# The attention stage of a two-layer kernel: four units in flight, sums and dot products 512 columns wide in column groups, ffn by signs in fp32r

**Profiler page.** How to read it: one execution, slowest core, us unless ns; L and a number is a source line. 1 busy time by engine, 2 the same in 40 slices (tenths; PEclk the granted TensorE clock), 3 DMA queues, 4 the chain that set the end, 5 groups by cost and what they waited for, 6 DMA issues and landing times. The chain is left out here.

```text
span 11955.0 us, 134021 instructions
## 1 busy us (share of the span) xinstructions
PE 9845.2 (82%) x33444; PEld 4443.4 (37%) x33444; DVE 9508.0 (80%) x9136; ACT 6411.5 (54%) x9994; POOL 8406.4 (70%) x4310
## 2 busy tenths in 40 slices
PE   3888888888888888888888888886899899889897
PEld 1222222222222222222222222222666666666664
DVE  5989999888999999999999998997566555555554
ACT  3776667766667766777667677664222222222221
POOL 3888888888888988888888889886233333333333
PEclk8899999999999999999999999998999999999998
DMA  5333433333333334433443333343000000000000
GB/s 162 91 98 89 108 98 96 90 98 97 99 98 98 92 94 105 102 91 94 99 99 101 95 98 96 91 105 95 14 21 20 19 22 18 22 18 22 19 19 17
DMA packets 517769, 899.93 MB, mean 75 GB/s; under 512 B 63736, under 2 KB 196128, under 8 KB 514720
## 3 DMA queue, kind: packets, MB, share of 16 engines
q1 hardware_dynamic: 516896, 890.04, 29.2%
HBM read 545.87 MB, written 75.50 MB: 52 GB/s over the span
## 5 line engine op out<-in xcount | busy, mean ns | idle before, releaser
L956 POOL TENSOR_TENSOR hc<-h,cq 128x1024 f32<-128x1024 f32 x2048 | 4800.0, 2360 | 779.1 <-DVE h L814 608.6
L704 ACT ACTIVATE dA<-dt,A 128x512 f32<-128x512 f32 x4096 | 2782.0, 687 | 2325.1 <-DVE h L814 2289.3
L814 DVE TENSOR_TENSOR_SCAN h<-dA,state,dbx 128x512 f32<-128x512 f32 x3072 | 3731.6, 1266 | 282.4 <-ACT dA L704 280.3
L564 PE MATMUL yp<-hc,both 128*64 128x512 f32 x8192 | 2249.4, 645 | 962.8 <-POOL hc L956 961.9
L796 DVE TENSOR_TENSOR dbx<-u,bB 128x1024 f32<-128x1024 f32 x1536 | 1871.2, 1218 | 355.3 <-PE bB L554 217.5
L564 PEld LDWEIGHTS yp<-hc,both 128*64 128x64 f32 x8192 | 451.6, 139 | 2538.7 <-POOL hc L956 1650.0
L814 DVE TENSOR_TENSOR_SCAN h<-dA,state,dbp 128x512 f32<-128x512 f32 x1024 | 1255.3, 1267 | 91.2 <-POOL dbp L946 91.2
L946 POOL TENSOR_TENSOR dbp<-u,bq 128x1024 f32<-128x1024 f32 x512 | 1206.6, 2357 | 154.4 <-DVE h L814 92.7
L554 PE MATMUL bB<-dbc,sel 128*128 128x512 f32 x2048 | 1290.7, 715 | 3.3 <-DVE dbx L796 3.3
L1709 POOL TENSOR_TENSOR a_xf<-a_xf,a_rs 128x2048 f32<-128x2048 f32 x32 | 144.6, 4520 | 1137.1 <-ACT a_rs L1395 1137.1
L468 PE MATMUL bP<-xc,w_xp 128*128 128x512 f32 x512 | 370.1, 863 | 485.8 <-ACT xc L660 485.8
(11 more groups left out here) (243 smaller groups left out, 15710.3 us busy)
## 6 DMA issues: line engine op xcount, KB each, us to landing
cq<-cd SPq DMA_DIRECT2D x1024, 256.0 KB, 4.1
bq<-cd SPq DMA_DIRECT2D x1024, 128.0 KB, 4.2
dt<-dt SPq DMA_DIRECT2D x512, 256.0 KB, 4.4
u<-u SPq DMA_DIRECT2D x512, 256.0 KB, 4.8
xs<-in_x_dram SPq DMA_DIRECT2D x16, 2048.0 KB, 8.1
xn<-in_x_dram SPq DMA_DIRECT2D x32, 1024.0 KB, 5.4
xr<-in_x_dram SPq DMA_DIRECT2D x32, 1024.0 KB, 5.4
x<-xr SPq DMA_DIRECT2D x32, 1024.0 KB, 5.7
```

What stands on the lines that cost most here:

```text
L564: ins = mm(yp[m * HALF:(m + 1) * HALF, s % 2, :], k["both"][:, :], hc[s % HR][:, m, :], start=False, stop=(s >= NS - 2))
L704: A(dA[:, m, :], dt2[q][:, s % 2, m, :], ACT.Exp, scale=k["A"][:, s % 2 * NM + m, s // 2:s // 2 + 1]).then_inc(dA_ready, 1)
L814: nc.vector.tensor_tensor_scan(h[s % HR][:, m, :], dA[:, m, :], src[:, m, :], start, ALU.mult, ALU.add).then_inc(scan_done, 1)
L956: tt(hc[s % HR][:, :, :], h[s % HR][:, :, :], cq[part % 2][:, kk % CPAIRS, :].unsqueeze(1).broadcast_to([P, NM, T]), ALU.mult).then_inc(hc ...
```

**Timings so far.**

| what | value |
|---|---|
| time, median of 3 (us) | 11962.42 (11959.52 to 11984.6) |
| profiled execution, its time (us) | 11956.88 |
| its span (us) | 11955.0 |
| mean granted TensorE clock | 0.927 |
| 9,000 to 10,000 us: TensorE busy (us) | 897.74 |
| 9,000 to 10,000 us: VectorE busy (us) | 591.68 |
| 9,000 to 10,000 us: GpSimd busy (us) | 365.90 |
| 9,000 to 10,000 us: ScalarE busy (us) | 211.63 |
| 9,000 to 10,000 us: granted clock | 0.97 |

**Reference program.**

```
t = t + attn(ln(t))            # attn returns query + out
t = t + ffn(ln(t))

attn(query), 8 heads of 64; the "sequence" of a position is the 4 images (n = 4):
  q = sigmoid(query @ Wq + bq);  k = sigmoid(query @ Wk + bk);  v = query @ Wv + bv
  sink_incoming     = 1 / (dot(q + eps, sum(k) + eps) + eps)
  source_outgoing   = 1 / (dot(k + eps, sum(q) + eps) + eps)
  conserved_sink    = dot(q + eps, sum(k * source_outgoing) + eps) + eps
  conserved_source  = clip(dot(k + eps, sum(q * sink_incoming) + eps) + eps, -1, 1)
  kv  = k^T (v * softmax(conserved_source / temperature) * 512)
  out = (q @ kv) * sink_incoming * sigmoid(conserved_sink)
  return query + out @ Wo + bo

ffn(x):
  y = x @ (sign(weight - mean(weight)) * mean(|weight|)) + bias
  return round(clip(y, -1, 1) * 7) / 7      # as y + (quantised - y)
```

**Change tried.** LN B and the ffn of unit i-1 move into iteration i, so that units i-1 (LN B, ffn, quantisation, store), i (chain, weighing, output projection), i+1 (projections, sums, dots) and i+2 (load, LN A, split) are in work together; X has three buffers. Sums and dot products are accumulated with 512-column matmuls against a 32-column mask, each into one of four groups of 32 PSUM rows; ScalarE copies the bank, and 8 and 16 small DMAs carry the rows to where `chain` reads them. The ffn's weights are the signs alone in fp32r; its input is split in two fp32r parts, and the scale is applied by ScalarE when it reads the result. `sq` moves from qd to prd, and some small buffers share memory.

```diff
-        wo, wf = sb("a_wo", [P, KT, C]), sb("a_wf", [P, KT, C])
+        wo, wf = sb("a_wo", [P, KT, C]), sb("a_wf", [P, KT, C], F32R)
...
-        X = [sb(f"a_X{j}", [P, KT, T]) for j in range(2)]
-        qn = sb("a_qn", [P, KT, T])
+        X = [sb(f"a_X{j}", [P, KT, T]) for j in range(XS)]
...
+        xf_hi, xf_lo = (sb(n, [P, KT, T], F32R) for n in ("a_xf_hi", "a_xf_lo"))
...
-        prd = [sb(f"a_prd{j}", [P, PAIR, W]) for j in range(2)]
+        prd = sb("a_prd", [P, 2, 2, T])
+        sq = prd[:, :, :, :].rearrange("p a b t -> p (a b) t")
...
+            def rows_of_sums(U):
+                sp.wait_ge(s_free, U + 1)
+                need(sp, w_ready, U)
+                for frm in (0, STRIP):
+                    for n in range(NB):
+                        sp.dma_start(gs[frm + n * HEADS:frm + (n + 1) * HEADS, 1, :],
+                                     sums[frm:frm + HEADS, n * W:(n + 1) * W]).then_inc(gs_ld, 16)
+            def rows_of_dots(U):
+                sp.wait_ge(g_free, U + 1)
+                for n in range(NB):
+                    for s in range(NB):
+                        a = (n * NB + s) * HEADS
+                        sp.dma_start(gs[a:a + HEADS, 0, :],
+                                     raw_dots[n * STRIP:n * STRIP + HEADS, s * W:(s + 1) * W]).then_inc(gs_ld, 16)
...
             def ffn(i, o):
+                b, no = at("f", i, o)
                 if o == 0:
-                    pe.wait_ge(xf_ready, i + 1)
-                need(pe, pr_free[o % 2], of_no(i, KT + o))
-                accumulate(pr[o % 2][:, :], [(wf[:, c, o * P:(o + 1) * P], xf[:, c, :]) for c in range(KT)])\
-                    .then_inc(pr_ready[o % 2], 1)
+                    pe.wait_ge(xl_ready, i)
+                need(pe, pr_free[b], no)
+                accumulate(pr[b][:, :], [(wf[:, c, o * P:(o + 1) * P], part[:, c, :]) for part in (xf_hi, xf_lo) for c in range(KT)])\
+                    .then_inc(pr_ready[b], 1)
...
             def feature_sums(U):
...
-                pairs = []
-                for at, src in ((0, q), (32, kx)):
-                    for n in range(NB):
-                        for c in range(KT):
-                            row = at + n * HEADS + 2 * c
-                            pairs.append((put[:, P - row:2 * P - row], src[:, c, n * W:(n + 1) * W]))
-                accumulate(bg[:, W:2 * W], pairs)
-
-            def dots(U, c):
-
-                pe.wait_ge(prd_ready, KT * U + c + 1)
-                for a in range(PAIR):
-                    row = a * HEADS + 2 * c
-                    ins = mm(bg[:, 0:W], put[:, P - row:2 * P - row], prd[c % 2][:, a, :],
-                             start=(c == 0 and a == 0), stop=(c == KT - 1 and a == PAIR - 1))
+                need(pe, s_free, U)
+                for c in range(KT):
+                    for frm, src in ((0, q), (STRIP, kx)):
+                        ins = mm(bs[frm:frm + STRIP, :], put[:, 6 - 2 * c:6 - 2 * c + STRIP], src[:, c, :],
+                                 start=(c == 0), stop=(c == KT - 1))
+                ins.then_inc(s_ready, 1)
+
+            def dots(U, x):
+
+                c, pair = x // 2, x % 2
+                if x == 0:
+                    need(pe, g_free, U)
+                pe.wait_ge(prd_ready, HALVES * U + x + 1)
+                for a in range(2):
+                    n = 2 * pair + a
+                    ins = mm(bg[n * STRIP:(n + 1) * STRIP, :], put[:, 6 - 2 * c:6 - 2 * c + STRIP], prd[:, x % 2, a, :],
+                             start=(c == 0), stop=(c == KT - 1))
                 ins.then_inc(prd_used, 1)
...
                 if n == 0:
-                    pe.wait_ge(g_free, i + 1)
+                    pe.wait_ge(gs_ld, 16 * ROWS * (i + 1))
```

The order of the work in an iteration after the change (TensorE, then VectorE, then GpSimd; `nxt(a)` is output tile a of the projections of unit i+1):

```diff
+                nxt(0)
+                if not first:
+                    mean_of(lnB_no(i - 1, 0))
+                nxt(1)
                 chain(i, 0)
-                nxt(0, 1)
+                nxt(2)
                 chain(i, 1)
-                nxt(2)
+                if not first:
+                    mean_of(lnB_no(i - 1, 1))
+                nxt(3)
                 chain(i, 2)
-                nxt(3, 4)
+                nxt(4)
                 chain(i, 3)
-                nxt(5, 6)
+                nxt(5)
                 chain(i, 4)
...
+                nxt(6)
+                if not first:
+                    for o in range(3):
+                        ffn(i, o)
+                spread_w(i, 0, 0)
+                if not first:
+                    ffn(i, 3)
+                spread_w(i, 0, 1)
+                if more2:
+                    mean_of(lnA_no(i + 2, 0))
+                nxt(7, {2: (1, 0)})
+                nxt(8, {1: (1, 1), 3: (2, 0)})
+                nxt(9, {2: (2, 1)})
+                nxt(10, {1: (3, 0), 3: (3, 1)})
+                nxt(11)
+                if more:
+                    feature_sums(i + 1)
+                if more2:
+                    mean_of(lnA_no(i + 2, 1))
                 for o in range(KT):
                     outp(i, o)
+                    if more:
+                        dots(i + 1, 2 * o)
+                        dots(i + 1, 2 * o + 1)
...
+                if not first:
+                    sumB(i - 1, 0)
+                    centre(lnB_no(i - 1, 0), xf, t2)
+                chain(i, 0)
+                if not first:
+                    sumB(i - 1, 1)
+                chain(i, 1)
+                chain(i, 2)
                 if more:
+                    sigmoid(i, 0, q, q_ready)
+                chain(i, 3)
+                if not first:
+                    splitB(i - 1)
+                chain(i, 4)
...
+                weigh(i, 0)
+                if more2:
+                    centreA(i + 2, j2)
+                if not first:
+                    quantise(i)
+                weigh(i, 1)
+                if more:
+                    sigmoid(i, KT, kx, k_ready)
+                weigh(i, 2)
...
+                    sumA(i + 2, j2, 1)
...
+                weigh(i, 3)
...
+                residual(i, j, 0)
+                if more2:
+                    scaleA(i + 2)
...
+                residual(i, j, 1)
                 if more2:
+                    splitA(i + 2)
...
+                residual(i, j, 2)
...
+                residual(i, j, 3)
...
+                add_up(i, 0)
+                add_up(i, 1)
+                if not first:
+                    finish(i - 1, 0)
+                add_up(i, 2)
+                if not first:
+                    finish(i - 1, 1)
+                add_up(i, 3)
+                if not first:
+                    finish(i - 1, 2)
+                    finish(i - 1, 3)
                 if more2:
+                    prepareA(i + 2, (j + 2) % XS)
```

More of the change, by code:

```diff
@@ L1000 @@
 QKV = 12
-OF = 8
 ROUND = 1.5 * 2 ** 23
@@ L1078, in attention_stage @@
         M = {n: masks[:, a, :] for a, n in enumerate(MASKS)}
-        X = [sb(f"a_X{j}", [P, KT, T]) for j in range(2)]
-        qn = sb("a_qn", [P, KT, T])
+        X = [sb(f"a_X{j}", [P, KT, T]) for j in range(XS)]
+        with ExitStack() as first_use:
+            qn, xf = (first_use.enter_context(nc.sbuf_tensor(n, [P, KT, T], F32)) for n in ("a_qn", "a_xf"))
+        xf_hi, xf_lo = (sb(n, [P, KT, T], F32R) for n in ("a_xf_hi", "a_xf_lo"))
         qn_hi, qn_lo = sb("a_qn_hi", [P, KT, T], F32R), sb("a_qn_lo", [P, KT, T], F32R)
@@ L1127, in attention_stage @@
         y_step, qd_ready, ste_step, res_ready = (sem(f"a_{n}") for n in ("y_step", "qd_ready", "ste_step", "res_ready"))
-        def lnA_no(U, n):
[L1131 to L1140, removed]
+        table = {}
@@ new lines, in attention_stage, with at @@
+        for a in range(QKV):
+            table["q", -1, a] = len(table)
+        for it in range(NU + 1):
+            for what, a in PR_ORDER:
+                if {"q": it + 1 < NU, "f": it > 0, "o": it < NU}[what]:
+                    table[what, it, a] = len(table)
+        for what, a in PR_ORDER:
+            for it in range(1, NU - 1):
+                assert table[what, it, a] == table[what, 2, a] + len(PR_ORDER) * (it - 2)
+        def at(what, i, a):
+            if isinstance(i, int):
+                n = table[what, i, a]
+                return n % 2, n // 2
+            n = table[what, 2, a]
+            return n % 2, len(PR_ORDER) // 2 * i + (n // 2 - len(PR_ORDER))
@@ L1142, in attention_stage, with lnB_no, at_most @@
+        def lnA_no(U, n):
+            return LN * U + n if isinstance(U, int) and U < 2 else 4 * U - 4 + n
+        def lnB_no(u, n):
+            return 4 * u + 6 + n - (LN * max(u - NU + 3, 0) if isinstance(u, int) else 0)
+        def at_most(i, limit):
+            return min(i, limit) if isinstance(i, int) else i
         block = ctx.enter_context(nc.Block())
         def units(eng, body):
[L1147 to L1151, removed]
@@ L1152, in units @@
-            body(NU - 2, 0, True, False)
-            body(NU - 1, 1, False, False)
+            body(0, 0, True, True, True)
```

(259 more changed lines are left out.)

219 lines of the change are left out of this document (108 added, 111 removed).

**Effect.** About level: a run takes 0.45% less time than it did.

The changed kernel takes 11,910.12 us (median of 5, 11,902.66 to 11,920.75) against 11,962.41 for the kernel before beside it: a ratio of 0.9955, with a 95% interval of 0.994 to 0.9969. It is faster, but by 52 us (0.45%) instead of 567, and outside the range; for an outcome this near to no change the prediction had given 2 chances in 100. The profiled execution spans 11,919.0 us; its mean granted clock is 0.905, before 0.927.

A forecast was written before the change was run, and what follows sets the result against it. The prediction took the order of TensorE's work, busy some nine tenths, to set a unit. Its sum of -17.3 - 5.4 + 4.5 = -18.2 us a unit, -582 over 32, some 15 given back, made 11,395 us (8 in 10: 11,240 to 11,640).

The forecast's parts named there:

- an outcome this near to no change: Whole kernel: the prediction gave "same" a chance of 0.02, beside faster 0.93 and slower 0.05.
- 18.2 us less a unit: Each of the 32 units: -17.3 (TensorE's work) - 5.4 (wait for the split) + 4.5 (row copies) us.
- TensorE's own work falls by 17.3 us: Per unit: dots 15.7 to 7.8 us, sums 7.9 to 3.9, ffn 14.2 to 8.8; together 17.3 us less.
- the three groups that it names: TensorE's dot products, sums and ffn matmuls, whose time per unit was forecast to fall.
- Neighbouring matmuls in different column groups overlap: Dots and sums: 512-column matmuls into alternating 32-row groups take 0.24 us each, against 0.44 for full-width ones.
- The wait for the split of the input goes: First projections: their 5.4 us wait per unit disappears, as the split is made an iteration ahead.
- The row copies lie bare by 4.5 us: Dot rows to chain: 16 small DMAs take 12 us with copy and landing; about 7.5 is covered, 4.5 left.
- VectorE's new order costs nothing net: VectorE's second split and new order: occasional output-matmul stalls, no net loss beyond waits the deeper pipeline removes.
- The weighing was expected to stall only sometimes: VectorE's order with weighing, quantising and centring will sometimes stall the output matmuls; no net loss counted.
- Nothing in the sum for the clock: The per-unit sum of -17.3 - 5.4 + 4.5 us has no term for the granted clock.
- Start and end: 15 us forecast: Filling and draining the pipeline around the 32 units gives back some 15 us.
- the 111 of the forecast: Length of a unit before the change, about 111 us, from 18 of each per-unit operation in 2,000 us.

**Why the prediction was wrong.**

What happened, in one sentence: TensorE was busy 12.4 us less in a unit of 108.7 us, as forecast in kind, but its waits doubled from 10.7 to 21.0 us, above all because VectorE, on which TensorE now waits at most steps, stands still beside GpSimd's long instructions, and also because the 16 small DMAs that carry the rows of the dot products are waited for, and because VectorE has more to do between two weighings; a unit became only 2.4 us shorter and the kernel 52 us faster (11,962.41 to 11,910.12 us, ratio 0.9955, 0.994 to 0.9969).

The forecast was 18.2 us less a unit, and it became 2.4 less. Of the 15.8 us between them 4.9 are TensorE's busy time, which fell by 12.4 and not by 17.3, and 10.9 are its waits, which rose by 10.0 where the sum had them fall by 0.9 (-5.4 for the split, +4.5 for the row copies). The steps one by one:

- **TensorE's own work falls by 17.3 us: right for the three groups that it names.** The dot products went from 14.9 to 6.5 us a unit (forecast 15.7 to 7.8, with one unit too few counted in the rows), the sums from 7.5 to 3.6 (7.9 to 3.9) and the ffn from 14.2 to 8.8 (8.8): 17.7 us together. TensorE's whole busy time fell only from 97.9 to 85.5 us, as the clock had fallen to 0.89 and the untouched matmuls took longer (the projections 46.0 us a unit instead of 42.6). With GpSimd's long work, 12 of 16 row copies and the quantising cut together, the same TensorE instructions took 78.5 us at 0.99, some 19 less than the kernel before.
- **Neighbouring matmuls in different column groups overlap: right.** 8 records of the dot products took 1.07 us, 0.13 each, against 0.44 for records of full width. The Trainium skill, TensorEngine Tiling (Array Packing), section Performance Considerations, states that a stationary operand of 32 columns allows 4x column tiling; the trace agrees, with the factor 0.44/0.13 = 3.4.
- **The wait for the split of the input goes: right.** TensorE had waited 5.4 us a unit for the input of the projections to be split in two fp32r parts; that wait is gone.
- **The row copies lie bare by 4.5 us: right as a wait, too small as a cost.** 16 issues took 10.68 us, 0.67 each, where I had 0.55, and TensorE waited 4.4 us a unit. With 12 of the 16 left out a unit was 5.8 us shorter and the kernel took 11,719.89 us.
- **VectorE's new order costs nothing net: this is the step that failed.** The prediction put the stalls from VectorE's new order at nothing beyond the waits that the deeper pipeline removes. Beside the split and the row copies TensorE had waited 5.3 us a unit before, and after it waited 16.6: 5.9 in the weighing, 5.7 for the products, 3.0 for the exponential and 2.0 for the rest. The main cause is that VectorE stands behind GpSimd. The prediction took the 6.47 us of the split, nearly three times its undisturbed 2.29, only as a length that might shrink, but it was VectorE standing behind GpSimd's 5.54 us addition to X. The change moved that addition and the output's additions beside the products, and the scaling of LN B beside the softmax step. Lengthening beyond the undisturbed time was 4.2 us a unit on the split and 0.4 on the softmax step before; after, it is 16 x (1.22 - 0.68) = 8.6 us on the products, 4.0 on the softmax step and 8 x (0.66 - 0.47) = 1.5 on the halves of the weighing. With GpSimd's neighbours of the products cut to 4 columns, products took 0.72 us and the kernel 11,728.69 us; with all its long work cut, the softmax step took 0.29 us instead of 4.24 and the kernel 11,507.89. The first cut puts the hold on the products at about 5.5 us a unit. The second, 12.3 us, also holds GpSimd's own length.
- **The weighing was expected to stall only sometimes.** TensorE waits 5.9 us a unit there (0.4 before). Cutting VectorE's three quantising instructions, which stand between the first and the second tile of the weighing, took 3.0 us off a unit (11,810.13 us).
- **Nothing in the sum for the clock.** TensorE paused more and was granted 0.89 instead of 0.97. When the three causes were cut it was granted 0.99, and its 85.5 us of work became 78.5. The waiting thus cost more than its own length.
- **Start and end: 15 us forecast, 38.5 measured** (16 at the start, 22.5 at the end). A unit before was 108.7 us, not the 111 of the forecast; its sum is of differences, so this moves it little.

The Trainium skill, SBUF — State Buffer, section SBUF: two separate sides, describes this hold: VectorE and GpSimd share one pair of ports, taken for a whole instruction, and a VectorE instruction with two SBUF inputs is blocked by a GpSimd one that reads SBUF. The trace agrees: the softmax step, with two SBUF inputs, ended 0.2 us after the GpSimd scaling that ran beside it and took 4.24 us, while the weighing's product, which reads one input from PSUM, took at most 694 ns in all 512 cases after and 692 before. By that rule the split's 6.47 us, in the trace of the kernel before, was the sign that ought to have been read in advance.

With the three cuts the kernel takes 11,145.97 us, 764 us below the changed one, with part of the arithmetic left out. The forecast gain was there, on TensorE, and was spent on waiting and on the clock that came with it. What stays open is how much of the 12.3 us of GpSimd's long work is its hold on VectorE and how much its own length in the weighing, what holds TensorE in the weighing for the 4.2 us a unit that are left without the quantising, and why the end of the stage is 22.5 us longer; none of these was tried.

**What to carry to other kernels.**

When a change takes work from the engine that bounds a kernel, write down for each new place of the other engines' instructions what runs beside them, not only what they wait for. An instruction that is far longer in one place than the same one elsewhere (6.47 against 2.29 us here) can tell of a partner that holds it, and the partner goes along when the order is changed. Gathering rows by many small DMAs costs their issue one after another, 0.67 us each here, so count the issues and not their 4 KB.

**What the runs showed of the hardware.**

- Matmuls of 512 columns into different groups of 32 PSUM rows overlap: with two groups in turn (the sums) 16 records took 3.56 us, 0.22 each, and with four (the dot products) 8 took 1.07, 0.13 each.
- VectorE's instructions with two SBUF inputs stand still beside GpSimd's: half of the 512 products took 0.69 us or less, and one that ran beside a GpSimd addition of 4.94 us took 4.98. GpSimd's instructions lengthen as well: its additions of the output took 1,280 to 1,310 ns on average before and 1,491 to 1,650 in the new order, where VectorE's products run beside some of them, and single ones 3.20 us.
- TensorE's granted clock, a mean over its levels of 1.2 and 2.4 GHz, was lower the more TensorE waited in a unit: 0.89 in the changed kernel with 21.0 us of waits, 0.94 without GpSimd's long work with 11.3, 0.97 in the kernel before with 10.7, and 0.99 with all three cuts with 4.9. Between the changed kernel and the one with all three cuts the same instructions took 85.5 and 78.5 us a unit.
- A DMA of 8 rows of 512 bytes, 4 KB, took SyncE 0.67 us to issue (16 in 10.68), and one of 256 KB took 0.55 (four in 2.22): the small one was not issued faster.
